# Layer norm features turned by DMA, last-stage statistics taken early, and zone features evicted by ScalarE alone

### What does this kernel compute?

```python
x = x + _layernorm(_L0_attn_ref(_layernorm(x), w_qkv, b_qkv, w_out, b_out))
x = x + _layernorm(_L0_ffn_ref(_layernorm(x), gate_cp, up_cp, down_cp))
# _L0_ffn_ref: weights are Catmull-Rom splines over few control points
gate_w = spline_reconstruct(gate_cp, INTER, HIDDEN)   # 8192 x 2048
up_w = spline_reconstruct(up_cp, INTER, HIDDEN)
down_w = spline_reconstruct(down_cp, HIDDEN, INTER)   # 2048 x 8192
inter = silu(hidden @ gate_w.T) * (hidden @ up_w.T)
out = inter @ down_w.T
```

### What does the change do?

- Output projection stage: TensorE's transposes and ScalarE's copies are gone; SyncE issues one DMA transpose of each row tile (128x2048 bf16) straight into xysb.
- Gate/up: every "ft" unit is evicted by ScalarE; VectorE took every third of the second token half (11 units).
- Down stage: the matrices dtr of two groups come in one DMA of 17 blocks, in place of one of 10 blocks for each group; they are asked for at other places of SyncE's queue, and so is the fifth set of weights, taps and masks, which now comes behind all 8 zones.
- Down stage, second half: each group's yb is transposed on TensorE (8 small matmuls) and VectorE takes four partial statistics of it, into sty.
- Last stage: mean and deviation are aggregated from sty; ScalarE adds the shift to the loaded residual rows; VectorE then computes turned rows times scale plus those, for 6 of 8 half tiles, ScalarE and GpSimd do the other 2; stores are of half a tile.

```diff
-NTR = 10
+NTR = 17
...
+        base = sum(len(h) for h in trans[g - 1]) if g % 2 else 0
+        trans.append([[(s, base + i) for i, (t, s, _) in enumerate(steps) if t == half] for half in range(2)])
+        tr[g // 2, :, 128 * base:128 * (base + len(steps))] = np.concatenate([m for _, _, m in steps], axis=1)
...
+                    def turn(to):
+                        y.wait_ge(norm_b, to + 1 if to < 7 else 9)
+                        y.dma_start_transpose(out=AP(xy, to * 128, [[16 * TPC, 128], [TPC, 16], [1, 128]]),
+                                              in_=xn[to % 2][:, :]).then_inc(f_turn[to % 2], 16)
...
-                        if 1 <= to and to + 2 < 8:
-                            y.wait_ge(norm_b, to)
-                            load(to + 2)
+                        if to >= 1:
+                            turn(to - 1)
+                            if to + 2 < 8:
+                                load(to + 2)
+                    turn(7)
+                    for i in range(2):
+                        y.wait_ge(f_turn[i], 16 * 4)
...
-                            if to >= 2 and q == 3:
-                                transposes(to - 2)
-                    transposes(6)
-                    transposes(7)
...
-                    def store_features(to):
-                        for g in range(2):
-                            s.wait_ge(tr_mm, 2 * to + g + 1)
-                            s.copy(AP(xy, (g * 8) * TPC + to * 128, [[16 * TPC, 128], [TPC, 8], [1, 128]]),
-                                   ptr[g][:, :]).then_inc(tr_ev, 1)
...
-                            s.wait_ge(tr_mm, 2 * (to - 1))
+                            s.wait_ge(f_turn[to % 2], 16 * (to // 2))
...
+            LAST = [(to, half) for half in range(2) for to in range(4, 8)]
+            BY_POOL = (1, 6)
...
-            BY_ACT = [(u[0] == "ft" and (u[1] == 0 or u[2] % 3 != 2)) or
+            BY_ACT = [u[0] == "ft" or
...
-                            y.wait_ge(z_mm, UNIT[("dsc", (s - 2) // 8, 2 * ((s - 2) % 8) + 1)] + 1)
-                        y.dma_start(out=dtr[s % 2][:, 0:NTR * 128], in_=d_tr_d[s % 8, :, :]).then_inc(dr_ld[s % 2], 16)
+                            y.wait_ge(z_mm, UNIT[("dsc", (s - 2) // 4, 4 * ((s - 2) % 4) + 3)] + 1)
+                        y.dma_start(out=dtr[s % 2][:, 0:NTR * 128], in_=d_tr_d[s % 4, :, :]).then_inc(dr_ld[s % 2], 16)
...
+                    def store_half(n):
+                        to, half = LAST[n]
+                        if n in BY_POOL:
+                            y.wait_ge(f_hi, 4 + BY_POOL.index(n) + 1)
+                        else:
+                            y.wait_ge(f_lo, 4 + n + 1 - sum(m < n for m in BY_POOL))
+                        y.dma_start(out=out_d[to * 128:to * 128 + 128, half * 1024:half * 1024 + 1024],
+                                    in_=xzone[to - 4][:, half * 1024:half * 1024 + 1024]).then_inc(o_st, 16)
...
-                        if z in (1, 4):
-                            down_set(3 + (1, 4).index(z))
+                        if z == 1:
+                            down_set(3)
+                    down_set(4)
                     edge_rows(0)
                     edge_rows(1)
                     down_set(5)
                     for g in range(NDG):
-                        down_trans(g + 2)
                         y.wait_ge(raw_mm, g + 1)
                         zone_rows(1, g)
+                        if g % 2 == 1:
+                            down_trans(g // 2 + 2)
...
-                        if 2 <= g + 2 < NDG:
-                            down_trans(8 + g + 2)
+                        if g in (2, 4):
+                            down_trans(5 + g // 2)
...
-                    for to in range(4, 8):
-                        store(to)
+                    for n in range(8):
+                        store_half(n)
...
+                    def add_last(n):
+                        to, half = LAST[n]
+                        x, yy = xzone[to - 4], xzone[to]
+                        p.wait_ge(f_norm, 8 + BY_POOL.index(n) + 1)
+                        p.tensor_add(x[:, half * 1024:half * 1024 + 1024], x[:, half * 1024:half * 1024 + 1024],
+                                     yy[:, half * 1024:half * 1024 + 1024]).then_inc(f_hi, 1)
...
+                    def turn_rows(g):
+                        n = UNIT[("yst", 1, g)]
+                        before_unit(("yst", 1, g))
+                        t.wait_ge(ya_ev, 8 + g + 1)
+                        t.wait_ge(yv_ev, 8 + g + 1)
+                        for i in range(8):
+                            mm = t.matmul(pt[4 + n % 2][:, i * 128:i * 128 + 128],
+                                          yb[(2 * g + i % 2) % 4][:, i // 2 * 128:i // 2 * 128 + 128],
+                                          ident[:, :], is_transpose=True, start=(i == 0), stop=(i == 7))
+                        mm.then_inc(z_mm, 1)
...
+                            if tg == 1 and g >= 1:
+                                turn_rows(g - 1)
...
+                    turn_rows(NDG - 1)
                     t.wait_ge(f_norm, 4)
-                    t.wait_ge(ya_ev, 16)
-                    t.wait_ge(yv_ev, 16)
+                    copied(t, UNIT[("yst", 1, NDG - 1)])
...
+                    def shift(to):
+                        m = mvf[slot(to)]
+                        s.wait_ge(f_shift, to + 1)
+                        s.wait_ge(f_ld[to - 2], 16)
+                        s.activation(xzone[to - 4][:, :], xzone[to - 4][:, :], AF.Identity, bias=m[:, 4:5],
+                                     scale=1.0).then_inc(f_norm, 1)
+
+                    def scaled(n):
+                        to, half = LAST[n]
+                        s.wait_ge(t_mm, 16 + 2 * n + 2)
+                        s.activation(xzone[to][:, half * 1024:half * 1024 + 1024], turned(to)[half][:, :],
+                                     AF.Identity, bias=0.0, scale=mvf[slot(to)][:, 3:4]).then_inc(f_norm, 1)
...
+                    def row_statistics(g):
+                        n = UNIT[("yst", 1, g)]
+                        v.wait_ge(z_mm, n + 1)
+                        for b in range(4):
+                            mm = v.bn_stats(sty[:, 48 * b + 6 * g:48 * b + 6 * g + 6],
+                                            pt[4 + n % 2][:, 256 * b:256 * b + 256])
+                        mm.then_inc(zv_ev, 1)
+
+                    def last_sum(n):
+                        to, half = LAST[n]
+                        x = xzone[to - 4]
+                        v.wait_ge(f_norm, 4 + to - 4 + 1)
+                        v.wait_ge(t_mm, 16 + 2 * n + 2)
+                        v.scalar_tensor_tensor(x[:, half * 1024:half * 1024 + 1024], turned(to)[half][:, :],
+                                               mvf[slot(to)][:, 3:4], x[:, half * 1024:half * 1024 + 1024],
+                                               ALU.mult, ALU.add).then_inc(f_lo, 1)
...
-                    for half in range(2):
-                        for to in range(4, 8):
-                            v.wait_ge(t_mm, 16 + 8 * half + 2 * (to - 4) + 2)
-                            for part in (2 * half, 2 * half + 1):
-                                v.bn_stats(stf[slot(to)][:, 6 * part:6 * part + 6],
-                                           turned(to)[half][:, part % 2 * 512:part % 2 * 512 + 512]
-                                           ).then_inc(f_bn, 1)
-                            if half == 1:
-                                v.wait_ge(f_bn, 16 + 8 + 2 * (to - 4) + 2)
-                                v.bn_aggr(mvf[slot(to)][:, 0:2], stf[slot(to)][:, :]).then_inc(f_agg, 1)
-                                if to >= 5:
-                                    invert(to - 1)
-                                if to >= 6:
-                                    add_low(to - 2)
-                    invert(7)
-                    add_low(6)
-                    add_low(7)
+                    row_statistics(NDG - 1)
+                    copied(v, UNIT[("yst", 1, NDG - 1)])
+                    for to in range(4, 8):
+                        v.bn_aggr(mvf[slot(to)][:, 0:2], sty[:, 48 * (to - 4):48 * (to - 4) + 48]).then_inc(f_agg, 1)
+                    for to in range(4, 8):
+                        invert(to)
+                    for n in range(8):
+                        if n not in BY_POOL:
+                            last_sum(n)
```

More of the change, by code:

```diff
@@ L308, in _down_plan @@
     trans, rows_of = [], []
-    tr = np.zeros((NDG, 128, NTR * 128))
+    tr = np.zeros((NDG // 2, 128, NTR * 128))
     lr = np.zeros((NDG, 128, 24 * 128))
@@ L334, in _down_plan @@
         n0, steps = best
-        trans.append([[(s, i) for i, (t, s, _) in enumerate(steps) if t == half] for half in range(2)])
-        tr[g, :, :128 * len(steps)] = np.concatenate([m for _, _, m in steps], axis=1)
+        base = sum(len(h) for h in trans[g - 1]) if g % 2 else 0
```

(64 more changed lines are left out.)

9 lines of the change are left out of this document (2 added, 7 removed).

### What does the profiler show before the change?

How to read it: one execution, slowest core, us unless ns; L and a number is a source line. 1 busy time by engine, 2 the same in 40 slices (tenths; PEclk the granted TensorE clock), 3 DMA queues, 4 the chain that set the end, 5 groups by cost and what they waited for, 6 DMA issues and landing times. The chain is left out here.

```text
span 1377.1 us, 22266 instructions; the slowest of 8 cores (1357.6 to 1377.1 us)
## 1 busy us (share of the span) xinstructions
PE 1201.6 (87%) x6936; PEld 599.6 (44%) x6936; DVE 648.8 (47%) x1098; ACT 570.1 (41%) x755; POOL 237.3 (17%) x247
## 2 busy tenths in 40 slices
PE   2889999999999999999899989847988885899931
PEld 1444555555555555555555554422333332453411
DVE  2662333333333343333444456763877883333516
ACT  2664333333333333333433333564766763231312
POOL 0001000010000110001200112330433441131422
PEclk9899999999999999999999999978999998899975
DMA  8754843377444684346756768642778849786483
GB/s 193 232 175 77 118 82 67 69 117 127 62 74 75 106 128 72 66 85 96 124 102 109 117 117 292 233 163 54 231 234 286 278 152 278 235 269 224 163 279 150
DMA packets 213150, 210.39 MB, mean 153 GB/s; under 512 B 140944, under 2 KB 175632, under 8 KB 206640
## 3 DMA queue, kind: packets, MB, share of 16 engines
q1 hardware_dynamic: 187024, 153.39, 40.1%
q0 software_dynamic: 26016, 55.59, 21.6%
HBM read 166.46 MB, written 43.25 MB: 152 GB/s over the span
## 5 line engine op out<-in xcount | busy, mean ns | idle before, releaser
L640 PE MATMUL pq<-x2T,wqk 128*128 128x512 bf16 x1536 | 358.5, 379 | 0.0
L1088 DVE TENSOR_REDUCE nmax<-pscore 128x1 f32<-128x256 f32 (+7 forms) x128 | 173.7, 1357 | 199.5 <-PE pscore L933 199.5
L1063 ACT ACTIVATE probs<-pscore,nmax 128x256 bf16<-128x256 f32 (+7 forms) x128 | 156.2, 1220 | 210.6 <-DVE nmax L1088 204.6
L640 PE MATMUL pq<-wvsb,x2T 128*128 128x512 bf16 x1024 | 242.5, 385 | 1.1 <-DVE x2T L701 1.1
L640 PEld LDWEIGHTS pq<-x2T,wqk 128*128 128x128 bf16 x1536 | 146.5, 98 | 148.2
L640 PEld LDWEIGHTS pq<-wvsb,x2T 128*128 128x128 bf16 x1024 | 99.3, 99 | 108.6 <-issue 7.7
L1111 DVE RECIPROCAL rsum<-pout 128x1 f32<-128x1 f32 x128 | 21.6, 169 | 202.6 <-PE pout L988 202.5
L607 POOL DMA_DIRECT2D wqk<-wqk x56 | 29.6, 529 | 493.0 <-PE pscore L933 360.9
L2074 DVE TENSOR_TENSOR gact<-gsil,pu 128x512 bf16<-128x512 bf16 x136 | 91.4, 683 | 26.4 <-ACT gsil L1940 11.1
L652 ACT ACTIVATE kT<-pq,bqkvsb 128x512 bf16<-128x512 f32 x64 | 44.0, 687 | 132.4 <-PE pq L640 132.4
L1625 POOL DMA_INDIRECT act_d<-gact,idxsb x68 | 69.9, 1027 | 139.2 <-DVE gact L2074 138.6
(11 more groups left out here) (163 smaller groups left out, 1463.3 us busy)
## 6 DMA issues: line engine op xcount, KB each, us to landing
xt<-x_row SPq DMA_DIRECT2D x16, 1024.0 KB, 6.4
act<-act_d SPq DMA_DIRECT2D x16, 1024.0 KB, 9.3
wqk<-wqk POOLq DMA_DIRECT2D x56, 256.0 KB, 4.5
xtD<-x_row SPq DMA_DIRECT2D x8, 1024.0 KB, 10.3
xmid<-xtD SPq DMA_DIRECT2D x8, 1024.0 KB, 7.8
gtp<-g_tp SPq DMA_DIRECT2D x34, 240.0 KB, 4.8
wvsb<-wv POOLq DMA_DIRECT2D x24, 256.0 KB, 6.2
dlr<-d_lr SPq DMA_DIRECT2D x8, 768.0 KB, 8.1
```

The source lines that it names most:

```text
L640: mm = t.matmul(pq[bank(n)][:, :], lhs, rhs, start=(hc == 0), stop=(hc == 15))
L1063: s.activation(P[n % 2][:, 0:w], ps[:, 0:w], AF.Exp, bias=nm[:, n % 2:n % 2 + 1], scale=1.0).then_inc(p_ev, 1)
L1088: v.tensor_reduce(nm[:, n % 2:n % 2 + 1], ps[:, 0:w], op=ALU.max, axis=AX.X, negate=True).then_inc(mx_ev, 1)
```

### How long did it take before?

| what | value |
|---|---|
| median of 3 runs | 1378.85 us (1378.66 to 1379.63) |
| the profiled execution's time / its span | 1378.69 us / 1377.1 us |
| spans of the 8 cores | 1357.6 to 1377.1 us |
| granted clock, mean of each core | 0.953 to 0.960 |
| PE busy | 1201.6 us (87%) |
| DVE busy | 648.8 us (47%) |
| ACT busy | 570.1 us (41%) |
| POOL busy | 237.3 us (17%) |

### What did the forecast say?

TensorE was taken to bound most of the kernel. Savings of 4 (output projection), 2 (gate/up), 8 (down) and 14 (last stage) sum to 28 us; 26 was taken off 1378.85, giving 1353 us, 8 times in 10 between 1343 and 1370.

### Did it help?

Run time went down by 1.5%.

The changed kernel takes 1357.74 us (median of 4 runs, 1354.88 to 1360.11) against 1378.76 us before in the same comparison: ratio 0.9849, 95% interval 0.9827 to 0.9871, or 21 us less. Executions in which the cores of a die show a lower granted clock and take longer are left out of every time and ratio compared in this document. The profiled execution of the changed kernel has a span of 1355.8 us on its slowest core, 5, the same core as before.

A forecast was written before the change was run, and what follows sets the result against it.

The forecast's parts named there:

- Last stage: End of kernel: statistics leave the path behind the transposes, last VectorE sum ends near 1352 us; 14 us less.
- Down stage, the cost of the new transposes: Down stage: the new transposes cost 64 small TensorE matmuls, 4 us more.
- Down stage, the wait for dtr: Down stage near 1309 us: earlier paired loads remove the wait and the low clock behind it; 8 us less.
- Down stage, the fifth set: Down stage: 1.5 MB of weights, taps and masks steps behind the zone loads TensorE waits for; 4 us less.
- Output projection: Output projection: gapless TensorE saves 8 us of transposes, copies hardly count, the DMA transpose costs at the end; net 4 less.
- Gate/up: Gate/up: VectorE, whose product ends most up matmul waits, is relieved of 7.5 us, ScalarE gets that work; net 2 less.
- The other side: Output projection: DMA transposes over 15 us delay row tiles, adding 30 us or more; kernel ends at 1385; slower overall: 0.10.

### Why was the prediction right, and which of its steps missed?

The 21 us are a sum of parts. The largest cut, and the main cause, is that less work stands behind the last transposes of the second layer norm: from the last transpose to the end the kernel took 28.9 us before and 12.4 after (median of the cores). With that part alone put back the stretch was 28.0 us. It is paid for in the down stage, where the early statistics need transposes of their own, so that this part is worth only about 6 us net of the 21: put back, the ratio to the kernel before rises from 0.9849 to 0.9894 (intervals of about 0.002 and 0.003 to either side), and the kernel is still 15 us faster than before. The others are the shorter output projection (4.7 us by the same measure, when TensorE's transposes and ScalarE's copies are put back) and a set of weights, taps and masks moved behind the loads that TensorE waits for (4 to 7 us of its stretch, 2.6 us with a wide interval in the time). These net parts were each measured against the whole, sum to 13.5 us, and need not add up to 21; how the rest divides is open.

- **Last stage.** The step said: statistics and normalization leave the path behind the transposes, the last sum ends near 1352 and the 4 MB of stores 7 to 9 us later, 14 us less. It was 16.5 us less (28.9 to 12.4). The first store left 2.5 us after the first transpose in place of 15.5. VectorE's last sum ended 8.9 us after the first transpose, at 1346.9 us, as the transposes themselves came 5.1 us earlier on the slowest core, and the kernel ended 9 us later. Right in mechanism, a little small.
- **Down stage, the cost of the new transposes.** The step said 64 small matmuls, 4 us. This is the step that failed by most. The matmuls took 4.2 us, but TensorE also stood idle for 6.2 us ahead of them, for ScalarE to free the PSUM bank, and on three of eight cores then fell to the lower clock for a while, which is the 0.9 us between 67.8 and 68.7. In four of the six waits, the two longest (3.9 us together) among them, the square root for another row tile stood ahead of ScalarE's copy and waited for VectorE. The half went from 57.0 us, on all eight cores with this part put back, to 67.8 or 68.7. The step priced an instruction by its busy time and left out the new order of waits that came with it.
- **Down stage, the wait for dtr**, the matrices of the cell sums. The step said the wait goes, 8 us with the low clock behind it. It went, on the four cores that had it (half of 65.5 to 66.6 us against 56.7 to 58.3 on the others). But these cores were quicker from there to the last transpose, so that in the kernel before the wait cost 4 to 5 us net, not 8. With the single loads of dtr put back, at their old places, and the rest kept, the half stayed at 67.8 us, without the wait: TensorE comes to the cell sums later, and the loads are then in time. With the last stage also put back the wait returned on four cores and the time changed by less than can be told (0.9901 against 0.9894). Its 8 us can't be counted on top of the rest.
- **Down stage, the fifth set.** The step said 4 us, since 1.5 MB steps behind the zone loads. The stretch from the last gate/up product to the first cell sum went from 48.2 to 41.9 us; with the set alone put back it was 48.5. Right in mechanism, a little small.
- **Output projection.** The step said TensorE runs there without gaps, so its transposes are on the path, 8 us saved; ScalarE's copies hardly count; 4 us are lost at the end to the DMA transpose; 4 net. The net is 4.8 us (108.2 to 103.4), and 108.0 with transposes and copies put back, but this is luck, as the mechanism was another. TensorE had gaps: it waited 24.4 us for ScalarE's normalized rows, 7 to 8 of them ahead of its last product, and ended its last product 5.4 us before VectorE closed the last attention row. VectorE, with its waits for ScalarE, set the pace before and after, with a row tile every 11.5 and then every 10.5 us. It is the copies, put at nothing, that held it: the square root that VectorE waits for stood behind them, 1.46 us a wait in place of 0.40, and 15.1 us in all in place of 7.6. TensorE became free 11.9 us earlier, VectorE 5.4 us. The end behind that cost next to nothing in the median of the cores, 17.7 us with the DMA transpose against 17.6, and up to 1.9 us on two of them. The two traces and the one with both put back show this; a run with the copies alone put back is missing.
- **Gate/up.** The step said 2 us less, for VectorE's relief. There is no effect above the 2.5 us by which this stage wanders: with VectorE's 11 evictions put back alone the ratio was 0.9854 against 0.9849. Neither the up matmul's wait for VectorE's product (15.7 to 24.1 us over the cores, 15.0 to 23.4 before) nor the product's wait for ScalarE's silu (8.4 to 13.5, 9.4 to 13.2 before) moved by more than the cores differ.
- **The other side.** The prediction feared a DMA transpose of over 15 us, behind which the row tiles would wait. On the slowest core it took 4.4 to 10.5 us to land, and VectorE's rows kept their period of 10.5 us on every core.

The sum of the forecast, 26 us, was 5 us above the 21 measured. Stage by stage, the down stage was to give 8 us and gave 1: 6.3 us up to the first cell sum and 0.7 in the moments and behind the long matmuls, less the 6.0 us (61.9 to 67.9) by which the median of the second half grew. The forecast of 1353 us held 1357.74 in its range because the last stage came out 2.5 us larger than said, and the output projection as large as said, though for another reason.

### What carries over to other kernels?

Work taken off the end of a kernel by doing it earlier is worth the difference, so price it where it lands: not by the busy time of the new instructions (4.2 us here) but with the wait for the buffer that they share (another 6.2 us). A wait that ends on a load in the old order may vanish by itself once anything ahead of it gets longer; undo the parts one by one before adding their gains. Before counting an engine's relief, look up which engine sets the row period of the stage (here VectorE, 11.5 us) and what that one waits for. An engine with slack still costs time when a short instruction that others wait for stands behind a long one in its program: 1.06 us a row here, for 1.9 us of copies.

### What did the runs show of the hardware?

The DMA transpose of one row tile, 128x2048 bf16 or 512 KB from SBUF to SBUF, can hold the queue that issues it. Line L1179 of the changed kernel (8 issues: least, median and most time of an issue, then from issue to landing), and the issues of the output projection (800 to 940 us) with KB and median us to landing:

```profile
L1179 SPq DMA_TRANSPOSE xysb<-xnD x8: 2017/7248/7890, 858.3 to 925.3; - x8
...
DMA to landing us min/median/max: 4.4/9.5/10.5
```

```profile
ytD<-part_d SPq DMA_DIRECT2D x8, 512.0 KB, 6.1
...
xysb<-xnD SPq DMA_TRANSPOSE x8, 9.5
```

The median issue takes 7.2 us of each 10.5 us row period on SyncE's queue. The transpose itself is not that long. All but the last were issued 0.4 to 1.0 us behind the 1 MB store of xmid, and while that store was in flight the issue went on until about its landing: 7.04 us where the store landed 7.5 us after the issue began, 7.89 where it was 8.0, 4.0 where it was 3.4. The last one, with no store just ahead of it, was issued in 2.0 us and landed in 4.4. The kernel before has 112 DMA transposes of up to this size in attention, of probs, and their issues took 1.2 to 2.3 us. That the store is what holds the issue fits all of these, and no run moved the store to test it.

```profile
857.74 0.43 SPq L1199 DMA_DIRECT2D xmid<-xtD  x1
858.28 7.04 SPq L1179 DMA_TRANSPOSE xysb<-xnD  x1
865.43 0.49 SPq L1167 DMA_DIRECT2D xtD<-x_row  x1
```

The packets of one transpose, once they moved, ran from first to last in 2.5 to 3.4 us, which is 155 to 213 GB/s with other transfers beside. The Trainium skill, Advanced Engine Details and Errata, section X-Bar Transpose (TRN2), says that transposing DMAs are as fast as regular ones and expects 350 to 400 GB/s per NeuronCore. This trace has a median landing of 9.5 us against the 6.1 of a plain load of the same size, but 4.4 us for the transpose with no store ahead, so it does not refute the first. The rate that it shows is well below the second, but no run here has transposes alone. The long issues did no harm here, since VectorE's rows still came every 10.5 us.

Packets of the core in the stretch from 800 to 935 us went from 7,380 to 24,851. Of the 17,471 more, 16,384 are packets of 256 bytes, 2,048 for each of eight tiles of 512 KB.
